# Bidirectional Mamba + MoE kernel: x kept whole in SBUF in the prologue, router in two halves among the first unit's tiles, last unit's z inside its iterations

**Trace summary.** How to read it: one execution, slowest core, us unless ns; L and a number is a source line. 1 busy time by engine, 2 the same in 40 slices (tenths; PEclk the granted TensorE clock), 3 DMA queues, 4 the chain that set the end, 5 groups by cost and what they waited for, 6 DMA issues and landing times. The chain is left out here.

```text
span 2639.7 us, 58883 instructions
## 1 busy us (share of the span) xinstructions
PE 2283.1 (86%) x16196; PEld 2079.0 (79%) x16196; DVE 2217.3 (84%) x2963; ACT 1588.7 (60%) x3063; POOL 2064.7 (78%) x1676
## 2 busy tenths in 40 slices
PE   3554789999999999999998999999999989998887
PEld 2544788888888888888888888888888888898776
DVE  6630889898999888988998888988989889998995
ACT  1133666666666666666665666666666666666543
POOL 1045778888888888888888888888888888888886
PEclk9966899999999999999999999999999999999999
DMA  5413112122222212121222212221222222121211
GB/s 174 141 23 96 46 55 79 48 82 48 72 65 57 73 42 78 48 80 49 71 64 58 71 44 76 48 81 49 71 64 65 63 70 52 46 70 33 79 35 26
DMA packets 118480, 171.19 MB, mean 65 GB/s; under 512 B 29458, under 2 KB 105874, under 8 KB 109908
## 3 DMA queue, kind: packets, MB, share of 16 engines
q1 hardware_dynamic: 88532, 138.79, 15.7%
q0 software_dynamic: 29696, 29.45, 7.7%
HBM read 138.35 MB, written 34.03 MB: 65 GB/s over the span
## 5 line engine op out<-in xcount | busy, mean ns | idle before, releaser
L1430 DVE SCALAR_TENSOR_TENSOR hy<-ps_hT,c_t,hy 128x512 f32<-128x512 f32 x1024 | 751.0, 733 | 73.9 <-PE ps_hT L1142 67.1
L639 POOL TENSOR_TENSOR bm<-duT,big 128x1024 f32<-128x1024 f32 x256 | 646.1, 2524 | 52.3 <-DVE hy L1417 36.5
L639 POOL TENSOR_TENSOR bm<-big 128x1024 f32<-128x1024 f32 x256 | 649.3, 2537 | 29.8 <-DVE hy L1417 26.8
L1081 PE MATMUL ps_m<-xbT,wmoe 128*128 128x160 f32 x4096 | 638.9, 305 | 13.4 <-ACT gs L808 13.3
L1417 DVE TENSOR_TENSOR_SCAN hy<-ps_a,bm 128x512 f32<-128x512 f32 x480 | 584.0, 1217 | 76.2 <-ACT ps_a L868 41.8
L1417 DVE TENSOR_TENSOR_SCAN hy<-ps_a,state,bm 128x512 f32<-128x512 f32 x480 | 613.3, 1278 | 39.1 <-ACT ps_a L868 38.3
L1142 PE MATMUL ps_hT<-cst,hy 128*128 128x128 f32 x4096 | 622.7, 281 | 25.2 <-DVE hy L1417 10.0
L1081 PEld LDWEIGHTS ps_m<-xbT,wmoe 128*128 128x128 f32 x4096 | 592.9, 196 | 18.6 <-issue 14.3
L1142 PEld LDWEIGHTS ps_hT<-cst,hy 128*128 128x128 f32 x4096 | 489.4, 144 | 113.1 <-issue 69.4
L868 ACT ACTIVATE ps_a<-big,negA 128x512 f32<-128x512 f32 x480 | 329.1, 690 | 156.7 <-DVE hy L1417 154.6
L868 ACT ACTIVATE ps_a<-dT,negA 128x512 f32<-128x512 f32 x480 | 329.0, 690 | 146.4 <-DVE hy L1417 144.7
(11 more groups left out here) (149 smaller groups left out, 3023.9 us busy)
## 6 DMA issues: line engine op xcount, KB each, us to landing
big<-bT_d SPq DMA_DIRECT2D x64, 1024.0 KB, 4.8
wmoe<-in_w12T SPq DMA_DIRECT2D x64, 256.0 KB, 3.5
wmoe<-in_w3T SPq DMA_DIRECT2D x64, 128.0 KB, 3.3
xnP<-xnT_d SPq DMA_DIRECT2D x64, 128.0 KB, 4.3
xnE<-xnT_d SPq DMA_DIRECT2D x60, 128.0 KB
out<-ygT POOLq DMA_DIRECT2D x60, 128.0 KB, 3.2
taps<-taps_d SPq DMA_DIRECT2D x8, 768.0 KB, 4.3
hy<-in_x SPq DMA_DIRECT2D x8, 512.0 KB, 4.3
```

The costliest lines, as they stand in the source:

```text
L639: eng.tensor_tensor(bm[j % 2][:], duT[uu % 2][:, 2 * half:2 * half + 2, :], bbc[:, bass.ds(q % 2, 1), n, :].broadcast_to([P, 2, H]), ALU.m ...
L1081: ins = eng.matmul(ps_m[up][:, f * CH:(f + 1) * CH], w12[w][:, k, c0:c0 + P], xbT[:, k, :], start=(k == 0), stop=(k == KD - 1))
L1430: eng.scalar_tensor_tensor(out=y[par][:, tt, :], in0=ps_hT[tt % 2][:, :], scalar=c_t[par][:, tt, bass.ds(it.q * NPI + n, 1)], in1=y[par][: ...
```

**Timings so far.**

| | before |
|---|---|
| time, median of 3 | 2637.44 us (2636.76 to 2642.39) |
| profiled execution | 2641.44 us, span 2639.7 us |
| VectorE busy | 2217.3 us (84%) |
| TensorE busy | 2283.1 us (86%), granted clock 0.954 |
| GpSimd busy | 2064.7 us (78%) |
| ScalarE busy | 1588.7 us (60%) |
| first 262 us: PE / DVE / ACT / POOL busy | 123.01 / 110.27 / 62.16 / 72.60 us |
| last 33 us: PE / DVE / ACT / POOL busy | 22.46 / 5.64 / 7.53 / 13.50 us |

**Reference program.**

```python
xn = _layernorm(x)                       # first normalisation
# attention part, forward and time-reversed, summed; E=512, N=16
xi, z = split(xn @ in_w); xi = silu(causal_conv4(xi) + conv_b)
dt, B, C = split(xi @ xproj_w); delta = softplus(dt @ dt_w + dt_b)
h[t] = exp(delta*A) * h[t-1] + (delta*xi) * B ; y = h.C + xi*Dp
attn = (y * silu(z)) @ out_w
# ffn part on the same xn: second normalisation with gamma, beta
xf = norm(xn) * ln_gamma + ln_beta
logits = clip(xf @ router_w.T); top-2 of 8 experts; softmax of the two
pos = cumsum(one_hot(experts)) - 1; kept = pos < 1280; slot = e*1280 + pos
yb = (silu(xb @ w1) * (xb @ w2)) @ w3    # xb = rows of xf in their slots
out = x + attn + sum of the kept slots' rows * weight
```

**Modification.**

- x is loaded whole (8 loads, each with a semaphore of its own) into the space of the iterations' broadcast tiles. VectorE only makes the statistics and the inverse roots, in batches of 4, 12 and 16 tiles; ScalarE applies both normalisations (Identity with a scale and a bias per partition).
- Gamma and beta are no longer applied to the xf rows. They are folded into the router's weights, and, where an expert's rows are turned, into the eviction (two 128x160 activations in place of one 128x320).
- Only xn is turned on TensorE; the logits are made from it, with a correction by mean and inverse root on VectorE.
- Choice, slot and weight are worked out in two halves of 16 tiles, each among the first unit's slices; GpSimd scatters the first half's entries as soon as they are there. The first unit's slices read xn in SBUF, not from DRAM. The taps of the other direction are made after the scatters.
- The copy of x into out is two transfers, waited for ahead of GpSimd's first row addition and no longer ahead of the first product.
- The last unit's z runs in its own four iterations, and its gate runs on VectorE among the last multiply-adds.

The iteration's code is else the same. The diff, cut:

```diff
--- before.py
+++ after.py
...
-SCATTERS = 4
+SCATTERS = 2
+HT = TILES // SCATTERS
+GROUPS = TILES // GT
...
+        xf = [tiles_of(view(hy, GT * D), GT) for _ in range(2)]
...
+            store_taps(0, taps)
+            store_taps(1, taps1)
+            first_bbc()
+            store_turned(7)
+            first_pro()
+            store_rows(7)
             for i in range(SCATTERS):
                 eng.wait_ge(s_scat[i], SCATTERED)
             load_from(0)
             load_to(0)
-            for t in range(0, TILES, GT):
-                eng.dma_start(out[t * P:(t + GT) * P].rearrange("(t p) d -> t p d", p=P), x[t:t + GT])\
-                   .then_inc(s_base, 16)
+            load_base(0)
+            load_base(1)
+            for g in (0, GROUPS - 2, GROUPS - 1):
+                done, value = xst_of(g)
+                eng.wait_ge(done, value)
+            def load_last(b, uu, q):
+                if not (isinstance(q, int) and q == 0):
+                    held(last_mm, q)
+                else:
+                    held(xi_mm, ITERS)
+                eng.dma_start(xnP[:], xnT_d[bass.ds(token_tile(b, uu, epi_tt(uu, q)), 1)]
+                              .rearrange("a p k t -> p (a k) t")).then_inc(last_in, 16)
...
                                             ALU.mult)
                 ins.then_inc(taps_made, 1)
...
+            def scatter(part):
+                eng.wait_ge(s_blank, 16)
+                eng.wait_ge(s_slot, part + 1)
+                eng.wait_ge(s_entry, part + 1)
                 for t in range(part * TILES // SCATTERS, (part + 1) * TILES // SCATTERS):
                     for k in range(2):
                         eng.indirect_dma_start(table_d, bass.IndirectOffsetOnAxis(ap=slot_sc[:, k, t:t + 1], axis=0),
                                                entry[:, k, t, :], None, bounds_check=SLOTS - 1, oob_is_err=False)\
                            .then_inc(s_scat[part], 16)
+            make_taps(0, taps)
+            scatter(0)
...
                 if now and isinstance(now.q, int) and now.q == 0:
                     held(du_done, 2 * now.g + 2 * TT)
-                    if isinstance(now.g, int) and now.g == 0:
-                        eng.wait_ge(s_base, 16 * (TILES // GT))
...
-            eng.wait_ge(stt_done, ITERS * NS + STT0)
-            for q in range(TT):
-                held(sz_done, ITERS - TT + q + 1)
-                eng.tensor_tensor(end_sz[q], y[(UNITS - 1) % 2][:, epi_tt(UNITS - 1, q), :], end_sz[q],
-                                  ALU.mult).then_inc(yg_done, 1)
...
+            def root(norm, b):
+                t0, t1 = BATCHES[b]
+                held(s_var, norm + 1)
+                eng.activation(sd[:, t0:t1], ve[:, t0:t1], ACT.Sqrt).then_inc(s_sd, 1)
+            def normed(group):
+                held(s_norm, (1, 2, 2, 2, 5, 5, 5, 5)[group])
+                for t in range(group * GT, (group + 1) * GT):
+                    eng.activation(x_all[:, t, :], x_all[:, t, :], ACT.Identity, bias=nm[0][:, t:t + 1],
+                                   scale=rs[0][:, t:t + 1]).then_inc(s_xn, 1)
+            def second(group):
+                held(s_norm, (3, 4, 4, 4, 6, 6, 6, 6)[group])
+                if group >= 2:
+                    held(s_xfst[group % 2], 16 * (group // 2))
+                for t in range(group * GT, (group + 1) * GT):
+                    held(s_xn, t + 1)
+                    eng.activation(xf[group % 2][:, t % GT, :], x_all[:, t, :], ACT.Identity, bias=nm[1][:, t:t + 1],
+                                   scale=rs[1][:, t:t + 1]).then_inc(s_xf, 1)
+            def turned(group):
+                if group >= 3:
+                    done, value = xst_of(group - 2)
+                    held(done, value)
+                    held(s_lg, (group - 1) * 2 - 2)
+                for pair in (2 * group, 2 * group + 1):
+                    held(s_turn, pair + 1)
+                    eng.activation(lnT_of(group)[:, pair % 2 * 512:pair % 2 * 512 + 512], ps_hT[pair % 2][:, :],
+                                   ACT.Copy).then_inc(s_lnT, 1)
...
+            def tanh_last(q):
+                held(last_mm, q + 1)
+                eng.activation(dT[0][:, bass.ds(q, 1), :].rearrange("p a e -> p (a e)"), ps_q[:, :], ACT.Tanh,
+                               scale=0.5).then_inc(last_t, 1)
...
             def xbT_out(g):
                 held(xbT_mm, g + 1)
                 held(u_mm, g * 4)
-                eng.activation(xbT[:], ps_m[1][:, 0:KD * CH].rearrange("p (k c) -> p k c", k=KD), ACT.Copy)\
-                   .then_inc(xbT_sb, 1)
+                for k in range(KD):
+                    ins = eng.activation(xbT[:, k, :], ps_m[1][:, k * CH:(k + 1) * CH], ACT.Identity,
+                                         bias=affine[:, 1, k:k + 1], scale=affine[:, 0, k:k + 1])
+                ins.then_inc(xbT_sb, 1)
...
+            normed(3)
             tanh_conv(0)
-            eng.wait_ge(s_dif, 1)
-            eng.activation(ev[:, 0, :], ev[:, 1, :], ACT.Exp).then_inc(s_exp, 1)
-            eng.wait_ge(s_w, 16 * 16)
+            root(3, 1)
+            turned(2)
+            proj_out(0)
+            second(0)
+            turned(3)
+            root(4, 2)
+            c_out(0, 0, 0)
+            second(1)
+            normed(4)
+            softplus_out(0)
+            exp_of(0)
+            normed(5)
+            softplus_log(0)
+            normed(6)
+            turned(4)
+            second(2)
+            xi_out(0, 1)
+            conv_first(1)
+            normed(7)
+            root(5, 2)
+            y_init(0, 0, 0, None)
+            turned(5)
...
+            softplus_log(3)
+            c_out(0, 3, 3)
+            second(7)
+            y_init(0, 3, 3, None)
+            make_negA(1)
...
+                eng.wait_ge(s_neg[d], 2)
+            eng.wait_ge(taps_out, 32)
...
+            def turn_group(group):
+                for pair in (2 * group, 2 * group + 1):
+                    eng.wait_ge(s_xn, 2 * pair + 2)
+                    if pair >= 2:
+                        eng.wait_ge(s_lnT, pair - 1)
+                    for t in (2 * pair, 2 * pair + 1):
+                        for c in range(KD):
+                            o = (t % 2 * KD + c) * P
+                            ins = eng.transpose(ps_hT[pair % 2][:, o:o + P], x_all[:, t, c * P:(c + 1) * P], ident)
+                    ins.then_inc(s_turn, 1)
...
+            turn_group(0)
+            logits(0)
+            fold()
+            turn_group(1)
+            xi_first(0)
+            turn_group(2)
+            conv_taps(0, 0, 0, 1, 0)
+            conv_taps(0, 0, 1, 1, 0)
+            proj(0, 0)
+            logits(1)
+            turn_group(3)
+            logits(2)
+            logits(3)
+            c_turn(0)
+            v_in(0, 0)
+            xi_first(1)
+            turn_group(4)
+            counts(0)
+            y_start(0, 0, None)
+            conv_taps(0, 1, 0, 1, 0)
+            turn_group(5)
+            logits(4)
+            conv_taps(0, 1, 1, 1, 0)
+            turn_group(6)
+            logits(5)
+            proj(0, 1)
...
             for q in range(TT):
-                for k in range(KD):
-                    ins = eng.matmul(end_bank[q][:, :], end_xn[q][:, k, :], in_w[d][:, k, E:2 * E],
-                                     start=(k == 0), stop=(k == KD - 1))
-                ins.then_inc(z_mm, 1)
-            for q in range(TT):
-                eng.wait_ge(sz_done, ITERS - TT + q + 1)
                 eng.wait_ge(yg_done, ITERS - TT + q + 1)
...
+            def stats(norm, b):
+                t0, t1 = BATCHES[b]
+                for t in range(t0, t1):
+                    if norm:
+                        eng.wait_ge(s_xn, t + 1)
+                    elif t % GT == 0:
+                        eng.wait_ge(s_x[t // GT], 16)
+                    ins = eng.bn_stats(st6[:, t, :], x_all[:, t, :])
                 step(ins)
-                eng.sem_inc(gates["dve"], 1)
-                for t in range(GT):
-                    ins = eng.bn_aggr(mv[:, t, :], st6[:, t, :])
+                for t in range(t0, t1):
+                    ins = eng.bn_aggr(mv[norm][:, t, :], st6[:, t, :])
...
+            def choose(half):
+                t0, t1 = half * HT, (half + 1) * HT
...
+                eng.wait_ge(s_lg, t1 // 2)
+                step(eng.tensor_tensor(ph, per_expert(crow[:, 0:EX]), mv[1][:, t0:t1, 0:1].broadcast_to(wide), ALU.mult))
+                step(eng.tensor_tensor(lgh, ps_m[0][:, t0 * EX:t1 * EX].rearrange("p (t e) -> p t e", t=HT), ph,
...
+                for t in range(t0, t1):
+                    ins = eng.max(out=m8[:, t, :], in_=lg[:, t, :])
+                step(ins)
...
+                eng.tensor_tensor(both[:, t0:t1, :], oh[0][:, t0:t1, :], oh[1][:, t0:t1, :], ALU.add).then_inc(s_places, 1)
+                eng.tensor_tensor(ev[:, 1, t0:t1], m8[:, t0:t1, 1], m8[:, t0:t1, 0], ALU.subtract).then_inc(s_dif, 1)
...
+            def place(half):
```

(187 more changed lines are left out.)

523 lines of the change are left out of this document (247 added, 276 removed).

**Effect.** The kernel now needs 4.1% less time.

The changed kernel takes 2535.15 us (median of 4, 2532.79 to 2537.78), against 2639.91 us for the kernel before on the same chip: a ratio of 0.9587, 95% interval 0.957 to 0.9603, about 105 us less. The profiled execution took 2533.89 us, with a span of 2532.2 us where the one before had 2639.7.

What follows compares the result with a forecast made beforehand. The prediction took the prologue to be bounded by stages in series, not by an engine. It took 98 us off there and 4 in the tail, 102 off 2637.4 us, for 2536 us, range 2514 to 2560.

Steps and rivals of the forecast that it cites:

- stages in series: Prologue before: bounded by normalisation until 131.72 us, router until 162.62, then scatters and slices, not by an engine.
- the sum: Whole kernel: 98 us from the prologue plus 4 from the tail, 102 us off 2637.4, about 2536.
- the first half's slots at 65 us: Prologue: first half's slots known at about 65 us, the second half's at about 105.
- the scatters' end at 148: Prologue: GpSimd's scatters, 82.5 us in all, start near 65 us and end near 148.
- the first scan at 168: Prologue's end: some 10 us for stalls and 10 for taps, bbc load and first product; first scan about 168, from 265.92.
- the 98 predicted: Prologue: first scan at about 168 us in place of 265.92, 98 us less.
- its 4 us: Tail: z and gate took 7 us; about 3 come back as gate multiplications on VectorE in the last unit.
- no longer stands before it: Prologue's end: the base copy no longer stands before the first scan; no size of its own given.
- both near 148 us: Prologue: scatters end near 148 us, slices near the same time, two more of 21 us after about 105.
- the affine passes and half of the turns off the first stage: Prologue's first stage: the change removes these and puts router and slices into one stream; no separate sizes.
- The feared 1.7 us for each of 64 iterations: Iterations: split eviction or later base copy shifts their order, eating 107 us, about 2645; slower given 0.02.

**Why the prediction was right, and where it was off.**

**The main cause.** The kernel is 105 us faster because the train of 64 scatters, 82 us long and needed ahead of the first scan, starts at 59.2 us in place of 162.6. The first scan moved with it, from 265.92 to 161.98. That could show only because the slices (the four steps of 128 tokens that prepare the first unit) came forward too: the first two now run among the router's steps, and the last one is done (its delta) at 144.4 in place of 234.6, 90 us earlier. With the first half's scatters held until both halves' slots are known, and nothing else changed, the first scatter moved to 102.8 us, the first scan moved by the same 44 us and 37.5 us of the gain were lost again (40 by the ratios to the kernel before). What brought the first slots forward by some 100 us is isolated only in part, below.

**The stages in series, and the sum.** The prediction read the prologue before as stages in series, normalisation, router, scatters, and not as a busy engine. That was right: no engine was busy half of those 262 us, though within the first stage VectorE set the pace (84 of its 128 us busy). It put the first half's slots at 65 us, the scatters' end at 148 and the first scan at 168; the trace has 57, 141 and 162. It predicted 2536 us and 2535.15 was measured, and a match within 1 us is luck. Between the two traces the prologue gained 103.9 us, 6 more than the 98 predicted, by the earlier slots; the first iteration gave 6 us back, which no term of the sum held; and the tail gained more than its 4 us. That makes 107.5 us between the spans, where the sum has 102. By the medians the gain is 104.8 us, and the kernel before took 2639.91 us in that comparison, 2.5 more than the 2637.4 from which the prediction subtracted. In the first iteration TensorE waited 5.6 us for the first gathered rows, whose gather took 11.6 us beside the copy of x into out. (Before, a gather beside the copy took 9.9 us, hidden behind GpSimd's own wait for the copy.) The prediction took the moved copy as free ("no longer stands before it"). It isn't quite: with the copy awaited again ahead of the first product the first scan came 9 us later, but the kernel lost only 3.5 to 5.8 us. Before the change GpSimd had waited 12.2 us there.

**Scatters and slices end together.** The prediction had them both near 148 us. In the trace the scatters end at 141 and the last slice's delta at 144.4. With half of the scatters left out, GpSimd was done 23.5 us earlier and the first scan came at 161.50 instead of 161.98. With the scatters started 43.6 us later it came 43.8 us later. So each chain alone would set nearly the same end; a further gain needs both shorter. Where the slices end went with TensorE's granted clock: with the old tail put back, and the prologue's code unchanged, the clock from 60 to 80 us was 0.59 in place of 0.76, the last delta was done at 151.0, and the first scan came 3.9 us later.

**What brought the slots forward.** The prediction named "the affine passes and half of the turns off the first stage" and the merging of router and slices, and gave no shares. Put back on VectorE, the passes of both normalisations cost 11 us (13.5 by the ratios). x loaded whole, alone in the kernel before, brought 8 us, though VectorE had waited 26.3 us for x there; the stores of turned tiles, queued behind the taps' stores, which in turn waited for weights behind the longer load of x, held an eviction for 17.9 us. The expectation that 20 to 26 us of these waits would come back, made after the result, was wrong: a wait that ends in a load isn't worth its length when another queue entry waits right behind it. Early scatters 37.5 to 40, engine of the normalisation 11 to 13.5, tail 7 to 9, copy 4 to 6 and x whole 8 make some 68 to 77 of 105 us. They were measured singly and don't have to add up. The remaining 28 to 37 were not isolated. The batched inverse roots (6 chains of small steps in place of 16), the halved turns and evictions, and the slices among the router's steps are in them, and no run tells those apart.

**The tail.** This term was mis-sized. The prediction took 7 us off for z (the gate's input) and the gate behind the last iteration and gave 3 us back as gate multiplications on the busy VectorE in the last unit, 4 net. From the end of the expert's last product to the end of the span the kernel before has 26.7 us and the changed one 18.4; with the old tail put back, and all else as changed, it is 28.1. So 8.3 to 9.8 us were taken off, not 7. What was given back was z, not the gate. Against the kernel with the old tail, the second and third iteration of the last unit took 32.96 and 32.79 us instead of 32.36 and 32.20: 0.6 us each, where z adds one VectorE pass of 0.67 us. In all 2.1 us were given back by the time of the last expert product. The four gate multiplications, two of them between the last multiply-adds and two behind, end at 2513.5 us, while TensorE still runs the expert's last product until 2513.8; they move the last multiply-add by 1 us and nothing that waits. Net that is 7.7 us in the traces, and with the old tail the kernel took 7.4 us more by the medians, 9.2 by the ratios.

The traces of before and after alone would hide the price of z: these two iterations took 34.02 and 33.88 us before, longer than with z. TensorE's granted clock fell in both of them, as in the 6 us from 2531.0 of the kernel before (the clock is the third number from the end), and was 1.00 throughout both iterations in the changed kernel:

```profile
2531.00:2537.00 6.00, 5.24 (x27) 5.21 (x28) 3.77 (x6) 2.66 (x5) 6.00 (x5) 0.72 0.24 86
```

So work added to an engine that is busy nearly all the time did cost its length, 0.6 of 0.67 us; the gate was free only because another engine's work ended later.

**The other side.** The feared 1.7 us for each of 64 iterations, from the expert rows' eviction in two pieces, did not come: from iteration 3 to iteration 64 the distance between the traces changed by 0.8 us and was never more than 2.3 us from where it began.

**Two short transfers at the seam.** The first scan waits for a load of row numbers of 1.2 KB that took 8.6 us from issue to landing, issued behind a 0.8 MB store, a 1 MB broadcast, two 0.5 MB stores and a tile load on the same queue. Before the change the same load took 1.6 us, issued 17 us behind the transfer before it on that queue, a broadcast that had long landed. The Trainium skill, "DMA: Bandwidth & Descriptors", section "Queues, rings and completion order", says that each DMA engine takes descriptors in the order of the ring. The trace agrees with a small load paying for the bytes ahead of it. No run moved that load ahead of them, and by these times that alone would bring only about 0.2 us: GpSimd also waits there for the last store of expert rows, issued at 147.01 and landed at 156.0.

**What to carry to other kernels.**

When a prologue is a chain of stages in series and ends in a long train of small transfers, look first for what starts the train: half of its inputs, worked out early, were worth 37.5 to 40 us here, more than which engine did the arithmetic (11 to 13.5 us) or how the data was loaded (8 us). Cut the other chain beside it to the same length and stop there. And before valuing a wait for a load at its length, ask which store or eviction stands next in the queue.

**What the runs showed of the hardware.**

- ScalarE took 586 to 591 ns for an Identity with scale and bias over 128x256 f32 from SBUF to SBUF, VectorE 403 to 406 ns for the same pass. ScalarE's eviction of 128x512 from PSUM took 587 ns, so the element count alone doesn't set its time.
- The 64 Identity passes needed no table of their own: no table load stands at their lines, though Sqrt, Tanh, Exp and Ln ran between them and loads of 1283 ns stand at those. The Trainium skill, "ScalarE: Activation LUTs", section "Table sets: the hidden batching unit", lists identity and copy among the functions that are in every set; the trace agrees.
- TensorE was granted 0.93 of its full clock in the first 40 us, in which it was busy for 23.1 us, and 0.59 to 0.67 in the three stretches of 40 us behind, busy for 29.7, 19.8 and 18.0: of its levels of 1.2 and 2.4 GHz it had the lower one for most of that time. Before the change it had 1.00 until 120 us, busy for 8.5, 19.7 and 20.9 us of each 40. What a full clock would have given was not tried. Three kernels with the same prologue up to the slices' end, one execution each, show a direction: with 0.84 from 60 to 80 us (the copy awaited early), 0.76 (the changed kernel) and 0.59 (the old tail) the last slice's delta was done at 141.9, 144.4 and 151.0. That the clock alone did it is not shown.
